# Phase 0's filler as pairs of 64-row tiles on two jobs, nine weight pieces, and sums apart from heads

**Profiler page.** How to read it: one execution, slowest core, us unless ns; L and a number is a source line. 1 busy time by engine, 2 the same in 40 slices (tenths; PEclk the granted TensorE clock), 3 DMA queues, 4 the chain that set the end, 5 groups by cost and what they waited for, 6 DMA issues and landing times.

```text
span 2659.7 us, 118466 instructions; the slowest of 8 cores (2630.8 to 2659.7 us)
## 1 busy us (share of the span) xinstructions
PE 2467.1 (93%) x49952; PEld 1509.5 (57%) x49952; DVE 1422.6 (53%) x3298; ACT 2209.6 (83%) x2165; POOL 424.0 (16%) x506
## 2 busy tenths in 40 slices
PE   4869999999999999999999999999899999998888
PEld 2535655655565565665556666556566565665444
DVE  4434454444656665655556565565354555554466
ACT  5869999999888888888888888888789899889621
POOL 2010000001111221210212122121010111102133
PEclk9989999999999999999999999999999999999999
DMA  5361221111323333322243332331421322213444
GB/s 145 64 109 38 51 50 39 31 23 42 51 58 69 71 59 63 71 51 39 55 71 67 71 67 56 54 67 44 93 51 44 63 64 63 63 36 106 122 99 115
DMA packets 237289, 172.58 MB, mean 65 GB/s; under 512 B 203104, under 2 KB 203104, under 8 KB 236384
## 3 DMA queue, kind: packets, MB, share of 16 engines
q0 software_dynamic: 37648, 108.30, 16.1%
q1 hardware_dynamic: 198544, 56.69, 13.4%
q10 hardware_dynamic: 576, 0.02, 0.0%
HBM read 115.95 MB, written 33.55 MB: 56 GB/s over the span
## 4 chain that ended last, share of the span: by engine, by line
PE 85%; ACT 5%; issue 4%; DMA 3%; DVE 2%; DVEq 1%; POOL 1%; POOLq 0%; ACTq 0%; SPq 0%
PE psO L842 18%; PE psF L878 17%; PE psB L821 12%; PE psF L874 9%; PE psA L821 9%; PE psF L897 8%; PE psF L913 7%; ACT s_pbuf L1105 4%; DMA s_xr<-x 1%; PE psF L906 1%; PE psF L919 1%; PE psA L823 1%; DMA s_aoT<-s_tok 0%; DMA s_tok<-s_xns 0%; ACT s_xns L1113 0%
## 5 line engine op out<-in xcount | busy, mean ns | idle before, releaser
L1105 ACT ACTIVATE s_pbuf<-psB,s_negb 128x1024 bf16<-128x1024 f32 x1024 | 1141.3, 1115 | 295.8 <-PE psO L842 273.3
L1105 ACT ACTIVATE s_pbuf<-psA,s_negb 128x1024 bf16<-128x1024 f32 x1024 | 1134.8, 1108 | 15.5 <-PE psA L823 15.4
L842 PE MATMUL psO<-s_vaug,s_pbuf 64*128 64x65 bf16 x32768 | 688.3, 191 | 27.4 <-DVE s_osum L1005 18.1
L842 PEld LDWEIGHTS psO<-s_vaug,s_pbuf 64*128 64x128 bf16 x32768 | 657.4, 95 | 53.1 <-issue 30.6
L878 PE MATMUL psF<-s_tok,s_wset 128*128 128x512 bf16 x1992 | 524.7, 387 | 11.2 <-issue 4.8
L821 PE MATMUL psB<-s_qt,s_kt 64*128 64x256 bf16 x2048 | 398.6, 275 | 57.8 <-ACT s_pbuf L1105 48.1
L821 PE MATMUL psA<-s_qt,s_kt 64*128 64x256 bf16 x2048 | 389.0, 270 | 33.1 <-issue 4.4
L823 PE MATMUL psB<-s_qt,s_kt 64*128 64x256 bf16 x2048 | 400.2, 275 | 0.0
L823 PE MATMUL psA<-s_qt,s_kt 64*128 64x256 bf16 x2048 | 395.8, 273 | 0.0
L821 PEld LDWEIGHTS psB<-s_qt,s_kt 64*128 64x128 bf16 x2048 | 116.1, 94 | 398.0 <-issue 373.8
L878 PEld LDWEIGHTS psF<-s_tok,s_wset 128*128 128x128 bf16 x1992 | 163.1, 98 | 241.3 <-issue 112.0
(11 more groups left out here) (183 smaller groups left out, 2135.5 us busy)
## 6 DMA issues: line engine op xcount, KB each, us to landing
s_xr<-x POOLq DMA_DIRECT2D x48, 512.0 KB, 4.8
mid<-s_xr POOLq DMA_DIRECT2D x32, 512.0 KB, 3.2
s_tok<-x SPq DMA_DIRECT2D x16, 512.0 KB, 20.4
s_xr<-mid POOLq DMA_DIRECT2D x16, 512.0 KB, 4.1
y<-s_xr POOLq DMA_DIRECT2D x16, 512.0 KB, 4.2
s_tok<-mid POOLq DMA_DIRECT2D x16, 512.0 KB, 6.3
y<-s_tok POOLq DMA_DIRECT2D x16, 512.0 KB, 3.5
s_wset<-wq_a POOLq DMA_DIRECT2D x16, 256.0 KB, 3.8
```

Source lines behind the costliest of these rows:

```text
L842: mm = q.matmul(psO[:, r * 512 + a * 65:r * 512 + (a + 1) * 65], pbuf[64 * r:64 * r + 64, o:o + 128], vaug[64 * r:64 * r + 64, v0 + hh * 6 ...
L1105: q.activation(pbuf[:, (n % RING) * 1024:(n % RING + 1) * 1024], psS[n % 2][:, :], AF.Exp, bias=negb[:, c % 4:c % 4 + 1], scale=0.125).the ...
```

**Timings so far.**

| | us |
|---|---|
| time before, median of 3 runs | 2664.5 (2657.9 to 2929.48) |
| the profiled execution's own time | 2661.3 |
| its span, slowest of 8 cores | 2659.7 (others 2630.8 to 2655.6) |
| TensorE matmul busy | 2467.1 (93%) |
| ScalarE busy | 2209.6 (83%) |
| VectorE busy | 1422.6 (53%) |

**Task.**

```python
x = x + attn_a(layernorm(x))      # 16 heads of 64, softmax(q k^T / 8) v, then Wo; biases
x = x + ffn(layernorm(x))         # x @ base_w.T + b, plus top-2 of 8 experts, LoRA rank 16
x = x + attn_b(layernorm(x))      # the same shapes, own weights, no bias
x = x + ffn(layernorm(x))
# x: (16, 2048, 1024) float32
```

**Change tried.** Four things are done. (1) In phase 0 (`LANES`) a filler job is two halves, over rows 0 to 63 and over rows 64 to 127 of the contraction. A slot runs the upper half of one job beside the lower half of the next, on two 64-row tiles and in two banks, part by part; what comes next (score, PV, one part) is chosen by `next_work` from estimated times. The one-shot jobs (`bound`, `ax`) go to the score buffers in phase 0. At the end of a head pair `finish` completes the halves that are needed. (2) `wffn` and the first `wo_load`, before one burst at the start of head pair 1, are nine tasks, one every 16 steps from step 72; the second `wo_load` is four. (3) `blk` becomes `sum`, which frees the PSUM sums, and `heads`, which is placed when VectorE is free or at the latest before the next `sum`. (4) Estimated durations and paces are altered (xload 6000 to 9000 ns, PACE of phase 0 330 to 360); phases 1 to 3 keep full-height filler.

```diff
+PARTS = {"q": 8, "k": 8, "v": 8, "wo": 8, "ffn": 9}
+PER_PART = {"q": 1, "k": 1, "v": 4, "wo": 1, "ffn": 1}
...
-TURNS = (2, 2, 2, 2)
-PROJ_END = 62
-PACE = (330, 590, 590, 590)
+TURN = 2
+PROJ_END = (54, 62, 62, 62)
+LANES = (True, False, False, False)
+PACE = (360, 590, 590, 590)
+SLACK, BEHIND, AHEAD, RUN = 300, 1500, 2000, 2000
+HUNGRY = (9000, 350, 350, 350)
+PIECEWISE = [("wo_load", 0, j) for j in range(4)] + [("wffn", j) for j in range(5)]
...
+    def next_work(self, line, proj, proj_target):
...
+        due = self.spent < line + (RUN if self.slot else 0)
+        fill = f_at is not None and f_at <= now
+        hungry = self.clock["scalar"] - now < HUNGRY[self.lane] and (self.lane == 0 or self.spent > line - BEHIND)
+        if p_at is not None and p_at <= now and (m % 8 > 5 or m < n - 2):
+            self.pv(m)
+        elif fill and due and not (hungry and s_at is not None and s_at <= now):
+            self.work(item)
+        elif s_at is not None and s_at <= now:
+            self.score(n)
+        elif p_at is not None and p_at <= now:
+            self.pv(m)
+        elif fill and self.spent < line + AHEAD:
+            self.work(item)
...
+def place_loads(s, n, tiles, pieces):
+    if n % 24 == 0 and tiles:
+        s.todo.append(tiles.pop(0))
+    if n >= 64 and n % 16 == 8 and pieces:
+        s.add(*pieces.pop(0))
...
-            if p == 0 and h == 1:
-                s.add("wffn")
-                s.add("wo_load", 0)
-            if p == 0 and h == 3:
+            if p == 0 and h == 5:
                 s.add("bst")
...
+        def piece(r, kind, c, m):
+            half = slice(64 * r, 64 * r + 64)
+            ps = bank[jobs[(kind,) + c].bank]
+            first, last = r == 0 and m == 0, r == 1
...
+            if kind in ("q", "k"):
+                p, h, g = c
+                w0 = {"q": 0, "k": 1024}[kind] + m * 128
+                return q.matmul(ps.rearrange("p (t j) -> p t j", t=4), wset[h % 2][half, w0:w0 + 128],
+                                xT_view(p)[half, 4 * g:4 * g + 4, m, :], start=first, stop=last and m == 7,
+                                tile_position=(64 * r, 0), skip_group_check=True)
...
+            elif name == "part":
+                lower, upper, i = at
...
+                for j in range(4):
+                    if lower and j < PER_PART[lower[0]]:
+                        half = piece(0, lower[0], lower[1:], i * PER_PART[lower[0]] + j)
+                    if upper and j < PER_PART[upper[0]]:
+                        mm = piece(1, upper[0], upper[1:], i * PER_PART[upper[0]] + j)
...
-            elif name == "blk":
+            elif name == "sum":
                 (b,) = at
-                p, h, g, _ = step_at(8 * b)
                 w.wait_ge(pv_done, 8 * (b + 1))
...
                 q.tensor_tensor(osum[:, :], osum[:, :], psO[:, 512:772], OP.add).then_inc(o_out, 1)
+            elif name == "heads":
+                (b,) = at
+                p, h, g, _ = step_at(8 * b)
...
-                q.dma_start(out=basew[:, :], in_=hbase).then_inc(d_ffn, 16)
+                else:
+                    o = slice((j - 1) * 2048, j * 2048)
+                    q.dma_start(out=basew[:, o], in_=hbase[:, o]).then_inc(d_ffn, 16)
...
-                q.dma_start(out=wow[:, :], in_=hwo["ab"[k]]).then_inc(d_wo, 16)
+                o = slice(j * 2048, (j + 1) * 2048)
+                q.dma_start(out=wow[:, o], in_=hwo["ab"[k]][:, o]).then_inc(d_wo, 16)
```

More of the change, by code:

```diff
@@ L126, in __init__ @@
         self.begun = None
+        self.lane = None
+        self.slot = None
+        self.half = None
+        self.halves = {}
+        self.heads = []
+        self.sided = {}
+        self.ended = 0
+        self.next_score = 0
+        self.next_pv = 0
+        self.new_step = True
+        self.proj = []
         self.spent = 0
@@ L188, in matmuls, with end_job @@
         if c + n == PIECES[kind]:
[L189 to L192, removed]
+            self.end_job((kind,) + at)
             self.begun = None
+    def end_job(self, item):
+        job = self.jobs[item]
+        job.no = self.ended
+        self.ended += 1
+        self.evicted[job.by] += 1
+        job.k = self.evicted[job.by]
+        self.order.append(("evict", (item[0], item[1:])))
+        end = max(self.clock[job.by], self.clock["tensor"] + SIGNAL) + EVICT[item[0]]
+        self.clock[job.by] = end
+        self.done[item] = end + SIGNAL
@@ new lines, in lane_bank, with bank_free, begin_slot @@
+    def lane_bank(self):
+        if self.half:
+            return 1 - self.jobs[self.half].bank
+        return min((0, 1), key=self.bank_free)
+    def bank_free(self, b):
+        return self.done[self.in_bank[b]] if b in self.in_bank else 0
+    def begin_slot(self, item):
+        if item:
+            self.halves[item] = len(self.halves) + 1
+            bank = self.lane_bank()
+            self.jobs[item] = Job(bank, "vector", self.in_bank.get(bank))
+            self.in_bank[bank] = item
+        self.slot = [item, self.half, 0, max(PARTS[i[0]] for i in (item, self.half) if i)]
+        self.half = item
@@ new lines, in parts @@
+    def parts(self, n):
+        lower, upper, c, total = self.slot
+        for i in range(c, c + n):
+            lo = lower if lower and i < PARTS[lower[0]] else None
+            up = upper if upper and i < PARTS[upper[0]] else None
+            self.order.append(("part", (lo, up, i)))
+            self.rowtiled = True
+            takes = max(PER_PART[j[0]] * COST[j[0]] for j in (lo, up) if j)
+            self.clock["tensor"] += takes
+            self.spent += takes
+            if up and i == PARTS[up[0]] - 1:
+                self.end_job(up)
+        self.slot[2] = c + n
+        if c + n == total:
+            self.slot = None
@@ L195, in score, with aside @@
+    def aside(self, item, n):
+        self.jobs[item] = Job(2 + 2 * (n % 2), "vector", self.sided.get(n), step=n)
+        kind = item[0]
+        self.clock["tensor"] += max(0, self.idle(n))
+        self.order.append(("mm", (kind, item[1:], 0, PIECES[kind])))
+        self.clock["tensor"] += PIECES[kind] * COST[kind]
+        self.sided[n] = item
+        self.end_job(item)
     def score(self, n):
@@ L212, in pv @@
             self.rowtiled = True
-        self.clock["tensor"] = t + 255
+        self.clock["tensor"] = t + 267
         if n % 8 == 7:
             b = n // 8
-            self.add("blk", b)
-            end = max(self.clock["vector"], self.clock["tensor"] + SIGNAL) + TAKES["blk"]
+            if self.heads:
+                self.small(self.heads.pop())
+            self.add("sum", b)
+            end = max(self.clock["vector"], self.clock["tensor"] + SIGNAL) + TAKES["sum"]
             self.clock["vector"] = end
-            self.done[("sum", b)] = end - 850
-            self.done[("blk", b)] = end
+            self.done[("sum", b)] = end
+            self.heads = [("heads", b)]
     def after(self, item):
@@ L243, in after @@
             p, t = at
-            out.append((("blk", (8 * p + 7) * 8 + t // 2), False))
+            out.append((("heads", (8 * p + 7) * 8 + t // 2), False))
             before = self.turns[kind].last.get(tile_slot(p, t))
@@ L345, in ready @@
         if item[0] in PIECES:
-            before = self.in_bank.get(self.banks[self.turn % len(self.banks)])
-            if before:
-                t = max(t, self.done[before[1]])
+            if self.lane is None:
+                t = max(t, self.bank_free(self.banks[self.turn % len(self.banks)]))
+            elif item[0] not in ASIDE and self.slot is None:
+                t = max(t, self.bank_free(self.lane_bank()))
         return t
     def free(self, item):
-        return engine_of(item) != "vector" or self.clock["vector"] <= self.clock["tensor"] + 150
+        if engine_of(item) != "vector":
+            return True
+        now, end = self.clock["tensor"], max(self.clock["tensor"], self.clock["vector"]) + TAKES[item[0]]
+        if self.clock["vector"] > now + 150:
+            return False
+        if self.slot and self.slot[1] and end > now + 1.6 * 216 * (self.slot[3] - self.slot[2]) + SLACK:
+            return False
+        return self.lane is None or self.next_pv % 8 < 6 or end <= now + 1000
     def place_small(self):
@@ L361, in place_small @@
             again = False
+            if self.heads and self.done[("sum", self.heads[0][1])] <= self.clock["tensor"] and self.free(self.heads[0]):
+                self.small(self.heads.pop())
             for tile in self.todo[:self.window + 1]:
@@ L376, in candidates @@
             for item in tile:
-                if item[0] in PIECES:
+                if item[0] in PIECES and (self.lane is None or item[0] not in ASIDE):
                     t = self.ready(item)
@@ L382, in candidates @@
         for item in proj:
-            t = self.ready(item) if item[0] in PIECES else None
+            t = self.ready(item) if item[0] in PIECES and (self.lane is None or item[0] not in ASIDE) else None
```

(195 more changed lines are left out.)

111 lines of the change are left out of this document (84 added, 27 removed).

**Outcome.** The edit cost 0.87% of the run time.

The kernel after is slower: 1.0087 of the time before, 95% interval [1.007, 1.0105]; runs of it took 2681.3 and 2682.7 us, against 2657.9 to 2664.5 us before.

The account below looks back on a forecast made before the run. ScalarE's exponentials were taken to bound phase 0. From 2664.5 us it took 17.5 for the weight-load wait, 5 for slowed steps and 5 for paired filler, giving 2637 us, range 2612 to 2660.

Parts of the forecast that it names:

- The exponentials bound phase 0: Phase 0: ScalarE's exponentials fill 78.70 and 77.41 of 80 us in undisturbed stretches, leaving some 2 to 3% idle.
- The burst of weights makes one wait of 17.55 us: Phase 0, 150 to 190 us: a tile of x queued behind two 2 MB weight loads makes ScalarE stand 17.55 us.
- nine pieces save that and 5 us more: Phase 0: spread weight loads remove the 17.55 us wait and some 5 us for slowed steps around it.
- The paired filler streams the same columns, drops the changes of tile shape, and gains some 5 us: Phase 0 on TensorE: a third to a half of 1.3 to 2.6 us idle per 80 us, over 450 us.
- Phases 1 to 3, and sums apart from heads, got nothing, within 10 us: Phases 1 to 3: filler unchanged, separate sums and heads only reorder VectorE; gain 0, uncertainty 10 us.
- The way to the slower side: All eight head pairs' first scores 3 to 4 us late, phases 1 to 3 another 15 us: 2675 us.

**Why the prediction was wrong.**

I forecast 2637 us, 1% faster, in a range from 2612 to 2660 us. The kernel became 0.87% slower (2681.3 and 2682.7 us). The main cause is the paired-lane filler of phase 0, in which a slot of TensorE's order runs the upper half of one job beside the lower half of the next: with full-height filler put back alone the kernel took 1.0009 of the time before [0.9978, 1.004]. Within it the slots' order costs some 29 us.

- *The exponentials bound phase 0.* Right for before (77 in 80 us, where 80 would fill it). After has 73 in the windows without weight loads, as ScalarE then waited for TensorE.
- *The burst of weights makes one wait of 17.55 us, and nine pieces save that and 5 us more.* The mechanism was right and the size somewhat high. With the pieces, full-height filler and the filler's old pace the kernel took 0.9937 of before [0.9899, 0.9976], some 13 to 17 us, and phase 0 was 15.8 us shorter; the 5 us did not show. But that gain needs the rest to stay as it was. With the paired filler, nine pieces and the same loads in one burst took the same time (1.0087 and 1.0096 of before): the pieces stopped a wait of 17.5 us and raised TensorE's stands (idle time in which it waits for no semaphore) in phase 0 from 18.2 to 34.1 us. And one of the nine is not a quarter of a matrix, as I had it, but three loads: LoRA's two matrices and the router's weights.
- *The paired filler streams the same columns, drops the changes of tile shape, and gains some 5 us.* This is the step that failed. I counted TensorE's work and left out the order in which it does it. A job now holds its PSUM bank for two slots, and the next job's lower half goes into the bank whose eviction has only begun; scores and PV tasks stand behind that in TensorE's queue. TensorE waited 14.2 us for filler banks in phase 0, where before had no such wait. With the slots' order kept and every matmul full height, the kernel took 1.012 of before [1.0098, 1.0143], against 1.0009 in the plain order with the same matmuls: the order alone costs some 29 us. ScalarE then waited 62 us for scores from 80 to 640 us, against 29.5 us.
- *The halves themselves* seem to have given a little, as I thought: 1.0087 [1.007, 1.0105] against 1.012 [1.0098, 1.0143] with full-height matmuls in the same order, so the intervals just overlap. The gaps under 0.5 us fell from 39.9 to 20.9 us. That fits the start of filler after a score: 0.10 us behind the score's last pair of matmuls with 64-row filler, 0.20 us with 128-row filler. The Trainium skill, "TensorEngine Tiling (Array Packing)", section "Key Properties", says that a change of tiling mode drains the engine; the trace agrees, with that 0.1 us.
- *Code was not in my sum.* The halves double the filler's instructions. TensorE stood 34.1 us without a semaphore in phase 0, against 9.4 before and 12.8 with full-height matmuls in the slots' order, and as this last kernel was no faster, what the code took was no more than what the missing changes of shape gave. With full-height filler cut into as many matmuls, in the plain order, the kernel took 1.0046 [1.0022, 1.0071] against 1.0009 uncut, some 10 us, with overlapping intervals.
- *The altered pace was not in my sum either.* I listed it and gave it nothing. In the full-height kernel the larger pace and earlier end, with five matmuls between two scores instead of three, cost some 0.5 to 0.7% (1.0009 against 0.9937) and hid the gain of the pieces. What the same numbers cost with the paired filler was not tried.
- *Phases 1 to 3, and sums apart from heads, got nothing, within 10 us.* That held: from the end of phase 0 on the kernel took 1999.8 us against 2006.5 (mean of eight cores).
- *The way to the slower side* that I named, the first scores of a head pair late by 3 to 4 us behind lone halves (run without a partner at its end) and a later eviction, and 15 us more in phases 1 to 3, with 2675 us (its parts make 2676 to 2684), was near, and my range ended below it. The number was partly luck: the first exponential of a head pair came 1.6 to 2.1 us late (12.1 us over seven head pairs, 0.1 us before), and phases 1 to 3 were shorter, not longer. With the v half that is left at the end of a head pair no longer run alone the 12.1 us fell to 3.6 and phase 0 of the profiled execution by 7.9 us, but the runs took 2679.0 and 2690.1 us, no gain in the time of the slowest core.

So the lone halves are part of the order's cost, with 12.1 us of late exponentials beside the 31.6 us by which phase 0 grew. How the rest divides between bank evictions, the one-shot jobs in the score buffers and the choice of score, PV or filler by estimated clocks stays open. The split of sums and heads was never run alone; the fastest kernel has it too.

**What to carry to other kernels.**

Where one engine paces a phase and another feeds it through two buffers, a change to the feeder is priced by the longest stretch between two feeds, not by its sum of work: here the exponential behind filler of 0.82 us came 0.03 us late in the median, behind 1.25 us 0.26 us late. A filler job that is made in two passes holds its bank through both, and here two banks then no longer covered the eviction (14.2 us of waits in phase 0, none before). And a removed wait shows only if pace and order are left alone: run it by itself before packing it with constants that were altered for something else.

**What the runs showed of the hardware.**

TensorE can stand in the middle of a task with no semaphore to wait for, I think where its loaded code ends. In phase 0 of the kernel after some 87% of the stands of 0.25 us or more lie 123 to 125 matmul records apart (or a multiple); nine in ten are shorter than 2.5 us. The longest, 11.84, 8.1, 6.9 and 6.4 us on four cores, came after the router's weights (rows of 32 bytes), one of LoRA's matrices, a tile of x and a quarter of a weight matrix had been queued within some two microseconds; from 246 to 256 us, around the 11.84 us, the times of all DMA packets sum to 1.54 of what 16 engines have. With the same loads issued in one burst no stand was longer than 3.0 us. The Trainium skill, "Runtime: NRT & Kernel Launch", section "Instruction fetch mechanics", gives blocks of 16 KiB or 256 instructions, which agrees with 16.4 KB a packet and with that spacing; it calls the cost of crossing a block mostly hidden, and if these stands are such crossings, here it was not: 34.1 us of phase 0 after, 9.4 us before.
